# Moving key placement behind LayerNorm's deviation on GpSimd, and a query placement ahead of a copy on ScalarE

**Trace summary.** One profiled execution on the slowest core, in us unless ns is written; L12 is line 12 of the kernel. 1 busy time (PEld: TensorE's weight loads), 2 busy tenths in 40 slices (PEclk: granted clock), 3 DMA queues, 4 the chain that ended last, 5 costly groups with the idle time before them and its releaser, 6 DMA issues.

```text
span 1352.7 us, 20722 instructions
## 1 busy us (share of the span) xinstructions
PE 1275.6 (94%) x7216; PEld 974.2 (72%) x7216; DVE 831.3 (61%) x2242; ACT 617.1 (46%) x1119; POOL 497.6 (37%) x480
## 2 busy tenths in 40 slices
PE   6999879999989989999999989999998999999997
PEld 4688746666668868787888866666665778878785
DVE  8856588888737845444544359888874754343322
ACT  3543236455544554444444414545545554444442
POOL 0243433333122324454434453244301544354443
PEclk9999989999999999999999989999999999999999
DMA  7200243434122013332222224111103322222232
GB/s 192 60 1 1 47 69 56 70 51 70 25 95 106 1 38 96 116 93 85 70 73 78 93 44 115 33 40 33 41 14 134 112 85 68 83 68 79 71 97 94
DMA packets 57303, 94.57 MB, mean 70 GB/s; under 512 B 13328, under 2 KB 18320, under 8 KB 57008
## 3 DMA queue, kind: packets, MB, share of 16 engines
q1 hardware_dynamic: 51504, 83.64, 22.1%
q0 software_dynamic: 5120, 9.12, 4.2%
q10 hardware_dynamic: 576, 0.50, 0.2%
HBM read 70.54 MB, written 2.36 MB: 54 GB/s over the span
## 4 chain that ended last, share of the span: by engine, by line
PE 81%; DVE 6%; issue 5%; ACT 4%; POOL 3%; DMA 1%; ACTq 0%; SPq 0%; POOLq 0%; DVEq 0%
PE PS L237 16%; PE PS L228 11%; PE PS L229 11%; PE PS L230 11%; PE PS L238 8%; PE PS L1769 5%; PE PS L1797 5%; PE PS L1747 5%; PE PS L482 3%; ACT PT L1561 2%; DVE PS L1632 1%; POOL HLM L1028 1%; PE PS L202 1%; PE PS L1781 1%; PE PS L1773 1%
## 5 line engine op out<-in xcount | busy, mean ns | idle before, releaser
L1028 POOL TENSOR_TENSOR HLM<-HFM,HHM 128x512 fp32r<-128x512 f32 x176 | 233.3, 1328 | 264.9 <-ACT HHM L989 150.8
L1105 DVE TENSOR_TENSOR HFM<-HR,GB 128x512 f32<-128x512 f32 x176 | 145.2, 831 | 295.7 <-POOL HLM L1028 270.1
L237 PE MATMUL PS<-W,HHM 128*128 128x512 f32 (+1 forms) x800 | 294.0, 402 | 5.9 <-POOL HLM L1028 5.2
L1561 ACT ACTIVATE PT<-PS 128x512 f32<-128x512 f32 (+1 forms) x352 | 177.4, 557 | 170.9 <-PE PS L1781 134.7
L1632 DVE CUSTOM_DVE_ANT_0 PS<-PS,MKB 128x128 f32<-128x128 f32 (+3 forms) x512 | 234.2, 523 | 22.8 <-PE PS L1747 22.6
L976 ACT ACTIVATE HR<-PS,B 128x512 f32<-128x512 f32 (+1 forms) x200 | 137.4, 687 | 218.2 <-PE PS L230 217.5
L238 PE MATMUL PS<-W,HLM 128*128 128x256 f32 (+1 forms) x800 | 223.9, 280 | 0.0
L237 PEld LDWEIGHTS PS<-W,HHM 128*128 128x128 f32 (+1 forms) x800 | 150.1, 188 | 51.4 <-POOL HLM L1028 15.4
L228 PE MATMUL PS<-XH,W 128*128 128x512 f32 (+1 forms) x400 | 158.5, 396 | 2.4 <-DVE W L619 2.2
L229 PE MATMUL PS<-XH,W 128*128 128x512 f32 (+1 forms) x400 | 158.2, 395 | 0.0
L230 PE MATMUL PS<-XL,W 128*128 128x512 f32 (+1 forms) x400 | 158.1, 395 | 0.0
(11 more groups left out here) (157 smaller groups left out, 2128.5 us busy)
## 6 DMA issues: line engine op xcount, KB each, us to landing
GB<-gates SPq DMA_DIRECT2D x64, 256.0 KB, 3.3
RAW<-in_m_w SPq DMA_DIRECT2D x50, 256.0 KB, 5.8
QZ<-QKH SPq DMA_DIRECT2D x124, 64.0 KB, 2.6
GB<-gates SPq DMA_DIRECT2D x32, 224.0 KB, 2.7
GB<-gates SPq DMA_DIRECT2D x32, 192.0 KB, 2.8
KS<-QKH POOLq DMA_DIRECT2D x80, 64.0 KB, 3.7
GB<-gates SPq DMA_DIRECT2D x32, 160.0 KB, 2.5
GB<-gates SPq DMA_DIRECT2D x32, 128.0 KB, 2.9
```

The costliest lines, as they stand in the source:

```text
L237: pe.matmul(PS[:, 4 + j, :].rearrange("p (a n) -> p a n", a=2), h_hi[:, tok], w, start=first, stop=False)
L1028: pool.tensor_tensor(HL[0:w, k % 2, :], h_tile(k), HH[0:w, k % 3, :].bitcast(F32), ALU.subtract).then_inc(ms["hl"], 1)
L1105: dve.tensor_tensor(HF[:, k % 2, :], HR[:, k % HRN, :], GB[:, n % NG, :], ALU.mult).then_inc(ms["h"], 1)
L1561: act.activation(PT[:, m % RING, 0:w], PS[:, st_bank(m), 0:w], ACT.Exp, scale=0.25).then_inc(A["exp"], 1)
```

**Timings so far.**

| | before |
|---|---|
| median of 3 runs | 1354.38 us (1353.08 to 1355.25) |
| profiled execution, its own time | 1354.49 us |
| its span in the profile | 1352.7 us |
| granted TensorE clock, mean | 0.982 |
| busy: TensorE, VectorE, ScalarE, GpSimd | 94%, 61%, 46%, 37% |
| chain that ended last: TensorE, VectorE, issue, ScalarE, GpSimd, DMA | 81%, 6%, 5%, 4%, 3%, 1% |
| KS<-QKH transfers on GpSimd's queue, 64 KB each, issue to landing | 3.7 us median, 80 of them |

**Reference program.**

```python
def _layernorm(x, axis=-1, eps=1e-05):
    m = jnp.mean(x, axis=axis, keepdims=True)
    v = jnp.var(x, axis=axis, keepdims=True)
    return (x - m) / jnp.sqrt(v + eps)
...
        qkv = x @ Wqkv.T + b_qkv                      # first attention layer, 16 heads of 16
        scores = jnp.einsum('bqhd,bkhd->bhqk', q, k) * scale
        scores = scores + bias[None, :, None, :]      # ALiBi, then the causal mask
        p = jax.nn.softmax(scores, axis=-1)
        ctx = jnp.einsum('bhqk,bkhd->bqhd', p, v).reshape(B, S, D)
        return ctx @ Wout.T + b_out
...
        q = _rope(q)                                  # second attention layer, 4 key/value heads
        k = _rope(k)
...
    x = x + _L0_attn_ref(_layernorm(x, axis=-1), ...)
```

**Modification.** In the first attention layer the entries PLACE(0, 2) and PLACE(0, 3) move from slots -2 and -1 to slots 1 and 2. In GpSimd's program they come to stand behind LN_VAR of slot 0, six DMA issues each. SyncE has only PLACE entries there, so its order stays.

In the second layer PLACE(0, 0) gets rank 5 in place of 6 in its slot. In ScalarE's program it comes to stand ahead of HI(0, 2), which has rank 6 in the same slot; no other engine's order changes.

```diff
-                    place_at = (s0 - 7, s0 - 2, s0 + 3, s0 + 8) if a else ((-3, -3, -2, -1) if first_layer else (-4, -2, 0, 2))
+                    place_at = (s0 - 7, s0 - 2, s0 + 3, s0 + 8) if a else ((-3, -3, 1, 2) if first_layer else (-4, -2, 0, 2))
...
                     for r in range(QUADS):
-                        put(place_at[r], 6, "PLACE", a, r)
+                        put(place_at[r], 5 if (a, r) == (0, 0) and not first_layer else 6, "PLACE", a, r)
```

**After the run.** Run time stayed within half a per cent, down by 0.31%.

| | before | after |
|---|---|---|
| median | 1354.82 us (1351.68 to 1357.42, 10 runs) | 1351.06 us (1348.78 to 1352.39, 10 runs) |
| ratio after to before | | 0.9969, 95% interval 0.9959 to 0.9978 |
| profiled execution's span | 1352.7 us | 1350.0 us |
| busy: TensorE, VectorE, ScalarE, GpSimd | 94%, 61%, 46%, 37% | 95%, 61%, 46%, 37% |

The kernel is faster by 3.8 us (the ratio gives 4.2 us, interval 3.0 to 5.6). The forecast was 8.7 us less and 1346.0 us, with a range up to 1350.5 us.

What follows compares the result with a forecast made beforehand. The prediction took VectorE's row maxima to set the pace at each attention layer's start, where TensorE has only score units. First layer 7.2 plus second 1.5 gave 8.7 us off 1354.4; it predicted 1346.0 us, range 1343.5 to 1350.5.

Steps and rivals of the forecast that it cites:

- VectorE no longer waits 5.8 us for GpSimd's deviation: First layer's start: with 12 of 18 key issues behind it, the deviation comes 6.0 us earlier; VectorE's 5.8 us idle goes.
- The bias add no longer slows the normalisation: First layer: GpSimd's bias add comes after twelve more issues; two tiles' 2.75 us should shrink by 2.0 us, 1.4 counted.
- way to the other side: Quad 1's transfers land late in crowded DMA, bias add slows a chain of maxima: 1355 us; within 0.2% had chance 0.05.
- Quad 1's transfers end near 167 us and land in time: First layer: these transfers are issued as before, end near 167 us; scores want them near 172 us, so no wait.
- VectorE and TensorE are nearly full behind both places, so the shift should last: Behind both layers' starts: the time saved there, 7.2 and 1.5 us, should last.
- Second layer, 1.5 us: ScalarE's half of first q leaves 2.0 us earlier; last key transfer (3.7 us median landing) then bounds near 805: 1.5 us.
- The sum: Both layers' starts together: 7.2 + 1.5 = 8.7 us off 1354.4, predicted as 1346.0 us.

Runs made afterwards that it cites:

- the first half alone: Only the first layer's part of the change (keys of quads 2 and 3 behind the deviation), against the kernel before: 1350.12 us against 1354.78, ratio 0.9969.

**Why the prediction was wrong.**

Forecast were 8.7 us, 7.2 in the first attention layer and 1.5 in the second, and 3.8 us were measured. The main cause: in the first attention layer the wait was removed as forecast, but the step behind it does not move with it. TensorE makes scores, VectorE takes their maxima, and these maxima go back by a DMA as one 8 KB row, which the transposed scores need. The change made the layer reach its first such row 6.9 us earlier, while the 16 DMA engines were still full of placement transfers (the copies of queries and keys to where the scores read them). The row took 7.0 us to land in place of 4.4 us at most, with TensorE idle for the last 2.4 us, and TensorE's clock fell behind that idle. Of 8.1 us won at the sixth score unit, the first of the second quad of heads, 3.1 us were left at the first product with V. With the last quad's 12 transfers issued behind the row, and GpSimd's bias add moved behind them, 7.5 us were left, and the kernel took 0.9943 of the time before in place of 0.9969.

- **VectorE no longer waits 5.8 us for GpSimd's deviation.** Right: the deviation starts at 166.80 us in place of 172.87 us, and VectorE has no idle time ahead of the normalisation.
- **The bias add no longer slows the normalisation (2.0 us, 1.4 counted).** Right, and all of it came: two tiles take 0.73 us in place of 2.75 us. The two together are 7.8 us, and 8.1 us were measured at the sixth score unit, of which 0.1 us was already there at the layer's first scores. That the bias add is the cause was shown when another order let it meet the second pair of tiles: 3.76 us in place of 0.73. In both cases the pair ends 0.48 us behind the end of the add. The Trainium skill has a mechanism for this ("SBUF — State Buffer", section "Who interferes with whom"): a tensor_scalar may enter a mode that needs the pair of ports it shares with GpSimd, and of the two instructions the one that was issued first holds the pair for its whole length, while the other waits. The trace of before agrees (the tiles start at 173.95 us, the add at 173.89); in the other order the tiles are recorded from 170.37 us and the add from 171.30 us, so that trace shows the wait but not that the second one waits. The maxima, which the bias add overlaps now, are not slowed (0.73 us beside it as without it), so this half of the forecast's way to the other side did not come.
- **Quad 1's transfers end near 167 us and land in time.** Nearly, and in part by luck: 167 us is the end of their issue. The last of them released the scores at 172.19 us, 5 us later, after 0.43 us of waiting, and nothing was lost by it at the maxima.
- **"VectorE and TensorE are nearly full behind both places, so the shift should last."** This is the step that failed for the first layer. It took the stretch behind the change as a block that moves as a whole, and put what could take the gain back there at nothing. These things do not move with it:
  - The DMA engines' backlog ends at 181 to 182 us whatever VectorE does. The row is issued 6.9 us earlier, and the transposed scores start only 4.3 us earlier. That it is the engines and not the queue was shown by sending the row from ScalarE's empty queue: 7.06 us, ratio 0.9972. The Trainium skill says the same ("DMA: Bandwidth & Descriptors", section "Issuing engines are not separate DMA queues"): transfers of all issuing engines run on the same 16 DMA engines, and another queue saves only the time to issue.
  - The clock fell from 185 to 192 us after the idle, and the lead falls from 4.3 to 3.1 us. With ten extra products in the wait it stayed full and the lead was 4.8 us, though the row landed no earlier; it is one trace, whose clock had also come back to 2.4 GHz over 4 us earlier than in the changed kernel, ahead of these products.
  - TensorE's clock was still at 1.2 GHz when the row was prepared: the transposes ahead of it take 1.05 us in place of 0.60 us and start later behind the maxima, so the row is 6.9 us ahead where the sixth unit is 8.1. By itself this cost nothing: with the 12 transfers out of the way the row was issued 6.8 us ahead, and the products with V came 7.5 us ahead.
- **The strongest way to the other side** named a crowded DMA, and put it at quad 1's transfers. The right resource, the wrong transfer: it was the next small one behind the bulk, whose landing TensorE's other work had hidden before.
- **Second layer, 1.5 us.** Wrong. From the copy ahead of the placement to the first scores it takes between 0.1 us more and 0.2 us less than before, and with ScalarE's earlier issue alone the kernel took 1354.93 us against 1354.78 (ratio 1.0, 0.9991 to 1.001). ScalarE does issue 2 us earlier, but the first quad's other transfers then share the engines with it: its low part lands 5.1 us after its issue in place of 4.1, SyncE's 5.5 us in place of 4.8. The last key transfer was costed at the page's median of 3.7 us from issue to landing; in this trace it took from 800.29 us to shortly before 806.01 us, and it is what releases the scores.
- **The sum.** 8.7 us off 1354.4 is 1345.7 us; the forecast says 1346.0.

Measured 3.8 us (3.0 to 5.6 by the ratio's interval) stand against a lead at the first product with V of 3.1 us in the changed kernel's trace and 4.2 us in that of the first half alone. Behind this place single traces differ by more than that. In the changed kernel the clock fell once more near 506 us, in a stretch between the two attention layers where the trace of before has 1.00, and its lead fell from 3.1 to 0.9 us (columns: the stretch; us, then busy us and count of TensorE, its weight load, VectorE, ScalarE, GpSimd; granted clock; busy share of the DMA engines; GB/s):

```profile
505.00:510.00 5.00, 5.00 (x20) 4.12 (x19) 4.86 (x14) 1.50 (x3) 2.78 (x3) 0.66 0.32 110
```

Of the six traces that hold the first layer's half, four lose 2.1 to 2.3 us there with such a fall, and two, the first half alone and the one with ten extra products, have none; the two traces without it have none either. Whether an earlier start makes this fall more likely, and so takes a part of the gain in some executions, stays open. Near 991 us, on the other hand, all six gain 1.6 us on the trace of before, whose clock falls there. So the ends of single traces (2.7 us apart here) are a poor measure for a gain this small; starts of the same instruction right behind the change show what happens there, and only the ratio of many runs shows the whole.

**What to carry to other kernels.**

When a wait is taken out of a stage, look at every transfer that the stage issues next, not only at those that the change moves: one that was issued after a burst had drained may now be issued into it, and a small transfer on the critical path can then wait for the rest of the burst, as the 8 KB row did here (7.0 us in place of 4.4 us at most). Order bulk transfers behind the small one that somebody waits for (3.7 us at most here); another queue didn't help while the engines were full (7.06 us). For a transfer in a burst take the landing time of that burst, not the median of the whole program (5.7 us in place of 3.7 for the last key transfer of the second layer).

**What the runs showed of the hardware.**

- Placement transfers of 64 KB within SBUF, issued by SyncE and GpSimd at once, keep the 16 DMA engines full at only 125 to 141 GB/s (the stretches above). 36 of them take from 163.5 us to about 181 us before and to about 182 us in the changed kernel. An 8 KB transfer issued about 5 us before the end of such a burst landed 7 us later, from SyncE's queue and from ScalarE's empty one.
- The bias add of GpSimd (2.3 to 2.4 us, SBUF to SBUF) stretched two tiles of tensor_scalar on VectorE from 0.73 us to 2.75 and to 3.76 us, and did nothing to maxima and subtractions that read PSUM (0.73 and 0.68 us beside it).
- An idle stretch of 2.4 us, with TensorE idle in part of the 4 us around it too (busy 1.61 of 4.00 us from 180 to 184 us), was followed by 1.2 GHz for 7 us in one execution and for half of that in another of the same code. Against the one trace with ten idle-filling products, which stayed at 2.4 GHz, the lead was 1.7 us smaller (3.1 us against 4.8) and 0.6 us smaller (4.2 against 4.8).
